# Splitting the expert number 128 by 8 instead of 64 by 16 in a product-key feed-forward stage

### What is the reference?

```python
sim = jnp.einsum('pbnhd,hkpd->pbnhk', q, keys)
s, i = jax.lax.top_k(sim, k)                       # k = 8, of 32 keys, twice
all_scores = sx[..., :, None] + sy[..., None, :]
all_idx = ix[..., :, None] * nk + iy[..., None, :]  # expert number 0..1023
scores, pk = jax.lax.top_k(all_scores, k)
idx = jnp.take_along_axis(all_idx, pk, axis=-1)
o = jnp.einsum('bnd,bnhkd->bnhk', inputs, key_in[idx])
o = gelu(o) * softmax(scores)
return jnp.einsum('bnhk,bnhkd->bnd', o, key_out[idx])
```

### What was edited?

The split becomes 128 high by 8 low values. A token's table then fills all 128 PSUM partitions, so each `place` matmul uses a tile of 64 rows by 128 columns with 16 moving columns in place of 64 by 64 with 32, and the two token tiles of a pair go to banks of their own (three pairs of banks in turn instead of two). A is built in units of 32 tokens, four slots; both one-hots lie in groups of four tokens, so that the values of one token's list stand 4 elements apart and no longer 128. `expert_out` runs over 128 rows and 8 steps in place of 64 rows and 16 steps; `expert_in` with one 128-column tile and 256 moving columns. The number table shrinks from 64 x 128 to 128 x 4 elements.

```diff
-HI, LO = 64, 16
+HI, LO = 128, 8
+PACK = 4
+A_SLOTS = 4
+UNITS = 4 * (OWN // 2)
+RING = 3
-        A = sb("A", [P, 2, HI, P], F16)
-        iota = sb("iota", [P, HI, P], F16)
+        A = sb("A", [P, A_SLOTS, Q32 // PACK, HI, PACK], F16)
+        iota = sb("iota", [P, HI, PACK], F16)
...
-                for l in range(4):
-                    for a in range(2):
-                        last = pe.matmul(PS[HALF * a:HALF * a + HALF, 4 + m % 2, P * l:P * l + P], kinT[:, 4 * lg + l, :],
-                                         ZT[:, P * (2 * p + a):P * (2 * p + a) + P], start=True, stop=True)
+                for l in range(2):
+                    last = pe.matmul(PS[:, 4 + m % 2, 2 * P * l:2 * P * l + 2 * P], kinT[:, 2 * lg + l, :],
+                                     ZT[:, 2 * P * p:2 * P * p + 2 * P], start=True, stop=True)
...
-                wait(pe, a_ok, p + 1)
+                wait(pe, a_ok, n + 1)
                 wait(pe, b_ok, p + 1)
-                wait(pe, pt_ok, n - 1)
+                wait(pe, pt_ok, n - RING + 1)
                 for t in range(Q32):
+                    u, k = divmod(t, PACK)
                     for a in range(2):
-                        u = (t + 16 * a) % Q32
                         r = slice(HALF * a, HALF * a + HALF)
-                        last = pe.matmul(PS[r, 2 * (n % 2) + u // 16, 32 * (u % 16):32 * (u % 16) + 32],
-                                         A[r, p % 2, :, Q32 * gi + u],
-                                         Bm[p % 2].rearrange("p c l t -> p (c l) t")[r, :, Q32 * gi + u],
+                        last = pe.matmul(PS[:, 2 * (n % RING) + a, 2 * LO * t:2 * LO * t + 2 * LO],
+                                         A[r, n % A_SLOTS, u, :, k],
+                                         Bm[p % 2].rearrange("p u c l k -> p u (c l) k")[r, Q32 // PACK * gi + u, :, k],
                                          start=True, stop=True)
...
-                for l in range(LO):
-                    for a in range(2):
-                        r = slice(HALF * a, HALF * a + HALF)
-                        last = pe.matmul(PS[:, 5 + a, 0:D], GG[p][r, l, :], kout[r, l, :], start=(l == 0), stop=(l == LO - 1))
+                for a in range(2):
+                    for l in range(LO):
+                        last = pe.matmul(PS[:, 6 + a, 0:D], GG[p][:, l, a, :], kout[:, l, :], start=(l == 0), stop=(l == LO - 1))
...
-                wait(dve, p_ps, 4 * (p - 1))
-                dve.tensor_tensor(A[:, p % 2], hi16[:, p:p + 1, :].broadcast_to([P, HI, P]), iota,
-                                  ALU.is_equal).then_inc(a_ok, 1)
+                wait(dve, p_ps, n - A_SLOTS + 1)
+                shape = [P, Q32 // PACK, HI, PACK]
+                dve.tensor_tensor(A[:, n % A_SLOTS], of_unit(hi16[:, p], gi).unsqueeze(2).broadcast_to(shape),
+                                  iota.unsqueeze(1).broadcast_to(shape), ALU.is_equal).then_inc(a_ok, 1)
...
             lo_ones(0)
             hi_hots(0)
             lo_hots(0)
+            hi_hots(1)
             split(OG - 1)
-            for p in range(OWN // 2):
-                more = p + 1 < OWN // 2
-                joined(4 * p)
-                if more:
-                    lo_ones(p + 1)
-                weigh(4 * p)
-                joined(4 * p + 1)
-                if more:
-                    hi_hots(p + 1)
-                weigh(4 * p + 1)
-                joined(4 * p + 2)
-                if more:
-                    lo_hots(p + 1)
-                weigh(4 * p + 2)
-                joined(4 * p + 3)
-                weigh(4 * p + 3)
-                if p > 0:
-                    finish(p - 1)
+            hi_hots(2)
+            for n in range(UNITS):
+                p, gi = divmod(n, 4)
+                joined(n)
+                if n + 3 < UNITS:
+                    hi_hots(n + 3)
+                weigh(n)
+                if gi == 0 and p + 1 < OWN // 2:
+                    lo_ones(p + 1)
+                    lo_hots(p + 1)
+                if gi == 3 and p > 0:
+                    finish(p - 1)
             finish(OWN // 2 - 1)
```

More of the change, by code:

```diff
@@ L201, in gated_block @@
         aT = carve([P, P])
-        wfn = A.rearrange("p a v t -> p (a v t)").bitcast(F32)[:, 0:2 * FH * D].rearrange("p (m d) -> p m d", d=D)
-        zcarve, _ = carver(A.rearrange("p a v t -> p (a v t)").bitcast(F32), P * HALF, 2 * FH * D)
+        A32 = A.rearrange("p s u v t -> p (s u v t)").bitcast(F32)
+        wfn = A32[:, 0:2 * FH * D].rearrange("p (m d) -> p m d", d=D)
+        zcarve, _ = carver(A32, P * HALF, 2 * FH * D)
         keyT = zcarve([P, 2, FH, NK])
@@ L237, in gated_block @@
         wFull = carve([P, 2, P])
[L238 to L242, removed]
+        Bm = [carve([P, P // PACK, 2, LO, PACK], F16) for _ in range(2)]
+        oh = carve([P, P // PACK, LO, PACK], F16)
+        GG = [carve([P, LO, 2, P]) for _ in range(OWN // 2)]
+        p2 = [carve([P, LO, 2, Q32]) for _ in range(2)]
+        Pt = [carve([P, LO, 2, Q32]) for _ in range(2)]
         yb = [carve([P, 2, D]) for _ in range(2)]
@@ L279, in gated_block, with placed, placed_both, of_unit @@
         y_out = [sem(f"y_out{n}") for n in range(2)]
-        def placed(gi, part):
-            two = PS[:, 2 * (gi % 2):2 * (gi % 2) + 2, :].rearrange("p b n -> p (b n)")
-            return two.rearrange("p (t c l) -> p c l t", c=2, l=LO)[:, part]
+        def placed(n, a, part):
+            return PS[:, 2 * (n % RING) + a, :].rearrange("p (t c l) -> p c t l", c=2, l=LO)[:, part]
+        def placed_both(n, part, order):
+            two = PS[:, 2 * (n % RING):2 * (n % RING) + 2, :]
+            return two.rearrange(f"p a (t c l) -> p c {order}", c=2, l=LO)[:, part]
+        def of_unit(ap, gi):
+            return ap[:, Q32 * gi:Q32 * gi + Q32].rearrange("p (u k) -> p u k", k=PACK)
         def wo_place(i):
@@ L299, in z_stats_at @@
             return g + 3, G4
-        TABLE_PIECES = 8
+        TABLE_PIECES = 1
         LN_STEPS = 11
@@ L428, in _ @@
                     sp.dma_start(kinT, key_in_T).then_inc(in_e, 16)
-                    for a in range(2):
-                        sp.dma_start(kout[HI * a:HI * a + HI], key_out.rearrange("(p l) d -> p l d", l=LO)).then_inc(in_e, 16)
+                    sp.dma_start(kout, key_out.rearrange("(p l) d -> p l d", l=LO)).then_inc(in_e, 16)
             def store(p, j, par):
@@ L545, in number_table @@
                     v = slice((g - 2) * HI // TABLE_PIECES, (g - 1) * HI // TABLE_PIECES)
-                    pool.iota(iota[:, v], pattern=[[1, HI // TABLE_PIECES], [0, P]], base=v.start, channel_multiplier=0,
+                    pool.iota(iota[:, v], pattern=[[1, HI // TABLE_PIECES], [0, PACK]], base=v.start, channel_multiplier=0,
                               allow_small_or_imprecise_dtypes=True).then_inc(iota_ok, 1)
@@ L799, in gelu @@
                 wait(act, o_ps, m + 1)
-                act.activation(GG[m // 4][:, 4 * (m % 4):4 * (m % 4) + 4].rearrange("p l t -> p (l t)"), PS[:, 4 + m % 2, :],
+                act.activation(GG[m // 4][:, 2 * (m % 4):2 * (m % 4) + 2].rearrange("p l a t -> p (l a t)"), PS[:, 4 + m % 2, :],
                                ACT.Gelu).then_inc(gel_sb, 1)
@@ L825, in second_part @@
             def second_part(n):
-                gi = n % 4
                 wait(act, p_ps, n + 1)
                 wait(act, pt_ok, n - 1)
-                act.activation(p2[gi % 2], placed(gi, 1),
+                act.activation(p2[n % 2], placed_both(n, 1, "l a t"),
                                ACT.Copy, scale=1.0 / W2_SCALE).then_inc(p2_sb, 1)
@@ L834, in _ @@
             lists_out(OG - 1)
-            for n in range(4 * (OWN // 2)):
+            for n in range(UNITS):
                 second_part(n)
@@ L999, in expert_in @@
                 if m == 0:
-                    pe.wait_ge(in_e, 48)
+                    pe.wait_ge(in_e, 32)
                 wait(pe, gel_sb, m - 1)
-                for l in range(4):
-                    for a in range(2):
-                        last = pe.matmul(PS[HALF * a:HALF * a + HALF, 4 + m % 2, P * l:P * l + P], kinT[:, 4 * lg + l, :],
-                                         ZT[:, P * (2 * p + a):P * (2 * p + a) + P], start=True, stop=True)
+                for l in range(2):
+                    last = pe.matmul(PS[:, 4 + m % 2, 2 * P * l:2 * P * l + 2 * P], kinT[:, 2 * lg + l, :],
+                                     ZT[:, 2 * P * p:2 * P * p + 2 * P], start=True, stop=True)
                 last.then_inc(o_ps, 1)
@@ L1057, in expert_out @@
                 pe.wait_ge(h_ok, 4 * p + 4)
-                pe.wait_ge(gel_sb, 4 * (OWN // 2))
                 wait(pe, y_ok, p)
-                for l in range(LO):
-                    for a in range(2):
-                        r = slice(HALF * a, HALF * a + HALF)
-                        last = pe.matmul(PS[:, 5 + a, 0:D], GG[p][r, l, :], kout[r, l, :], start=(l == 0), stop=(l == LO - 1))
+                for a in range(2):
```

(36 more changed lines are left out.)

### What did one profiled run look like?

One profiled execution on the slowest core, in us unless ns is written; L12 is line 12 of the kernel. 1 busy time (PEld: TensorE's weight loads), 2 busy tenths in 40 slices (PEclk: granted clock), 3 DMA queues, 4 the chain that ended last, 5 costly groups with the idle time before them and its releaser, 6 DMA issues.

```text
span 480.2 us, 15650 instructions; the slowest of 8 cores (471.1 to 480.2 us)
## 1 busy us (share of the span) xinstructions
PE 394.5 (82%) x5972; PEld 327.5 (68%) x5972; DVE 379.9 (79%) x1309; ACT 279.4 (58%) x561; POOL 232.4 (48%) x502
## 2 busy tenths in 40 slices
PE   1337999999999999999999988859614368999995
PEld 0123787887788778877887777737303358999995
DVE  6345898999999999999989997539999968655611
ACT  2345899999999899999999655326511121010100
POOL 6631648777877877787788521521364400000000
PEclk9985999999999999999999998959955565557576
DMA  6555754645546546445344292000000000000000
GB/s 162 110 114 142 179 129 93 165 126 111 135 116 155 145 95 168 123 101 127 108 114 99 68 227 52 2 1 2 3 1 1 1 1 3 2 14 1 12 3 22
DMA packets 61674, 38.80 MB, mean 81 GB/s; under 512 B 15648, under 2 KB 54560, under 8 KB 61472
## 3 DMA queue, kind: packets, MB, share of 16 engines
q1 hardware_dynamic: 61600, 37.80, 32.4%
HBM read 28.35 MB, written 9.18 MB: 78 GB/s over the span
## 4 chain that ended last, share of the span: by engine, by line
PE 50%; DVE 18%; ACT 15%; issue 9%; DMA 3%; POOL 3%; SPq 1%; ACTq 0%; POOLq 0%; DVEq 0%
PE PS L1049 11%; PE PS L908 8%; PE PS L920 8%; PE PS L1063 5%; ACT AR L756 5%; PE PS L932 4%; DVE AR L1313 4%; ACT AR L699 4%; PE PS L892 3%; ACT AR L751 3%; PE PS L853 3%; PE PS L898 3%; DVE AR L1300 2%; PE PS L861 2%; DVE AR L1269 2%
## 5 line engine op out<-in xcount | busy, mean ns | idle before, releaser
L1194 DVE TENSOR_REDUCE AR<-PS 128x16 f32<-128x1024 f32 x64 | 77.9, 1217 | 18.0 <-PE PS L898 17.9
L751 ACT ACTIVATE AR<-PS 128x512 f32<-128x512 f32 x128 | 70.6, 604 | 30.9 <-PE PS L908 30.1
L1171 DVE TENSOR_TENSOR AR<-PS,AR 128x512 f32<-128x512 f32 x128 | 82.5, 686 | 2.2
L920 PE MATMUL PS<-AR 128*64 128x18 f32 x2048 | 72.1, 213 | 6.7 <-issue 2.2
L756 ACT ACTIVATE AR<-AR 128x512 f32<-128x512 f32 x128 | 73.9, 636 | 0.0
L920 PEld LDWEIGHTS PS<-AR 128*64 128x64 f32 x2048 | 66.0, 138 | 10.9 <-ACT AR L751 5.5
L908 PE MATMUL PS<-idf,AR 128*128 128x128 f32 x512 | 67.6, 276 | 0.0
L1049 PE MATMUL PS<-AR,A 64*64 64x32 f16 x1024 | 57.7, 277 | 7.3 <-DVE AR L1263 6.8
L1049 PEld LDWEIGHTS PS<-AR,A 64*64 64x64 f16 x1024 | 57.0, 200 | 8.1 <-issue 7.7
L908 PEld LDWEIGHTS PS<-idf,AR 128*128 128x128 f32 x512 | 58.8, 143 | 0.1
L499 POOL TENSOR_SCALAR AR<-X,ln_mean,ln_rstd 128x128 f32<-128x128 f32 x114 | 49.9, 449 | 1.7
(11 more groups left out here) (131 smaller groups left out, 774.5 us busy)
## 6 DMA issues: line engine op xcount, KB each, us to landing
AR<-k_d SPq DMA_DIRECT2D x96, 64.0 KB, 3.0
AR<-q_d SPq DMA_DIRECT2D x96, 64.0 KB, 4.8
X<-in_x SPq DMA_DIRECT2D x8, 512.0 KB, 7.4
AR<-in_ctx_T SPq DMA_DIRECT2D x16, 256.0 KB, 5.7
k_d<-AR SPq DMA_DIRECT2D x16, 256.0 KB, 2.6
q_d<-AR SPq DMA_DIRECT2D x16, 256.0 KB, 4.1
AR<-in_mask SPq DMA_DIRECT2D x8, 256.0 KB, 4.8
AR<-kpos_d SPq DMA_DIRECT2D x16, 128.0 KB, 4.7
```

The source lines that it names most:

```text
L751: act.activation(e_sb[:, 512 * n:512 * n + 512], PS[:, 5 + n, :], ACT.Copy).then_inc(e_T_sb, 1)
L920: last = pe.matmul(PS[64 * c:64 * c + 64, 7, 18 * p:18 * p + 18], ET[i % 2][:, p, 64 * c:64 * c + 64], Vt[g % VBUFS][:, t, c, p], start=Tr ...
L1171: dve.tensor_tensor(E[i % 2][:, hs, :], PS[:, 3 + n, :].rearrange("p (h k) -> p h k", k=S), rows(smax[:, hs], S), ALU.subtract).then_inc(s ...
L1194: dve.tensor_reduce(smax, PS[:, 3:5, :].rearrange("p b (h k) -> p (b h) k", k=S), AX.X, ALU.max).then_inc(max_ok, 1)
```

### What were the times without the change?

| what | value |
|---|---|
| time, median of 3 | 482.12 us (481.1 to 483.21) |
| profiled execution: its own time, span of the slowest core | 481.95 us, 480.2 us |
| spans of the 8 cores | 471.1 to 480.2 us |
| PE, DVE, ACT busy | 82%, 79%, 58% of the span |
| first `place` matmul | 389.46 us from the span's start |
| last pair: `finish` on DVE starts | 477.34 us, 0.48 us long |
| `joined`, `weigh` on DVE, one unit | 0.69 us each |
| `second_part` on ACT, one unit | 0.60 us |
| granted TensorE clock in the last eighth of the span, page's tenths | 5, 5, 7, 6 |

### What happened to the run time?

The edit saved 4.8% of the run time.

The changed kernel takes 461.99 us (median of 4), the kernel before 482.66 us in the same comparison. The ratio is 0.952, 95% interval 0.945 to 0.960: faster by 4.8%. (The highest of the four runs, 476 us, was disturbed on one die and is not part of the ratio.) The profiled execution took 463.0 us with a span of 460.9 us; its slowest core is core 2, before it was core 5.

What follows compares the result with a forecast made beforehand. It took TensorE to bound the last 91 us, at 20.8 us a pair. 4.5 us from the start and about 3.5 us from each of four pairs, less 1.5 us for waits, gave 465 us (456 to 478).

Steps and rivals of the forecast that it cites:

- set the pace of the last stage: Last 91 us: TensorE was the bound, at some 20.8 us a pair, while VectorE had only 14 us of work.
- The granted clock: Placing before the change: 56 ns a matmul at clocks of 0.50 and 0.89, so the clock does not limit it.
- the lower bound: Placing after the change: at best 1.85 us for a unit.
- The scores row: Profile row of the scores matmuls on a 64 by 128 tile: 29.4 us for 1024, 29 ns each at full clock.
- the upper end: Placing after the change: 3.65 us for a unit where the clock stays at its lower level.
- nearly even: A pair in the last stage: VectorE needs 16.6 us, TensorE 17.1 us, so a still faster TensorE gains little.
- The first placing: Start of the last stage: shorter first A and Bm operations take about 4.5 us off before the first matmul.
- The sum: Whole kernel: savings at the start and in four pairs, less new waits, 17 us off, giving 465 us.
- The case that came: Last stage: if placing falls to 29 ns a matmul, VectorE sets the end and the kernel takes 458 us.
- The 1.5 us set aside for new waits: Last stage: allowance for new waits between TensorE and VectorE, subtracted from the saving.
- The other side: VectorE building A: runs of four at half rate, 4.4 us a unit, kernel about 492 us; chance of slower 0.07.

### Why was the prediction right, and where it missed?

The measured cause, outright: the kernel became faster because a placing matmul fell from 56.3 ns to 19.1 ns, 57.7 us to 19.6 us for the 1024 of them, and what made it fall is above all that its weights are now read from 4 elements apart and no longer from 128. With the new layout alone, on the old split, a matmul took 31.3 ns and the kernel 466.0 us. With the new split alone, the values left 128 elements apart, a matmul took 63.7 ns and the kernel 510.6 us, 5% longer than before; when there the weights alone are brought to 4 elements apart, a matmul takes 19.4 ns and the kernel 456.6 us.

Point by point:

- TensorE was said to set the pace of the last stage before the change, at 20.8 us for a pair. The trace agrees: it was busy for 82.6 of the 87.9 us from the first placing matmul to the last `finish`.
- The granted clock was said not to limit placing, since two units took the same time at 0.50 and at 0.89. That held: after the change a unit takes 1.24 us at 0.50 and 1.23 us at 1.00.
- Placing was forecast at 1.85 to 3.65 us for a unit, 2.7 us in the mean, from the scores matmuls on a tile of the same width (29 ns each with 64 moving columns). This is the step that missed: it took 1.23 us, below the lower bound. The scores row had four times the moving columns, and the upper end rested on a lower clock, against the very rows that showed no effect of it. TensorE therefore needs about 11 us for a pair of token tiles (four units and 6.2 us for the output) and not 17.1 us.
- The prediction named the layout nowhere as a cause. It read the tile's shape as the reason, from one row that differed from the old placing in tile, columns and step at once: the weights of the scores matmuls too lie 4 elements apart. The tile without the layout made the kernel slower, 510.6 us. That placing became cheap at all was thus forecast for a reason that doesn't hold by itself; the change happened to bring the one that does, and so far the forecast was lucky.
- A was forecast to cost 2.2 us a unit, at the old rate for each element; it takes 2.28 us. VectorE was put at 16.6 us for a pair and takes 15.9 us. That runs of four elements don't slow it is what the Trainium skill says too (VectorE: DVE Perf Modes, What auto-detection actually checks): 16-bit operands with a step of one are enough for two elements in each cycle; the trace agrees, with 4096 elements in 2.28 us in the new layout and 8192 in 4.42 us in the old one.
- The two engines were called nearly even, so that a still faster TensorE would bring little. That is why the total came out right although placing was forecast at twice its time: VectorE sets the pace. Halving the A operation of twelve of the sixteen units showed it directly: the stage fell from about 69 to 55.6 us, and the kernel took 446.6 us.
- The first placing was forecast to start 4.5 us earlier; the time between the first one-hot and the first placing fell by 4.2 us, from 8.8 to 4.6 us.
- The sum: 465 us was forecast, 462.0 us measured. The case that came is the one in which placing takes 29 ns or less and VectorE sets the end. It was put at 458 us, but the prediction's own terms (4.5 us at the start, and 20.8 less 16.6 us for each of four pairs) give 461 us. In the profiled executions 4.2 us came off at the start and 18.9 us in the stage, and the slowest core reached the stage 3.8 us later than the slowest core before, so 19.3 us. The 1.5 us set aside for new waits don't show while units follow one another: VectorE has no gap there.
- The other side, runs of four elements at half of VectorE's rate, did not happen. It was put at 492 us; its own terms (25.4 us for a pair in place of 20.8 us, and 4.5 us off at the start) give 496 us.

What the step does to a read is told by the Trainium skill (SBUF — State Buffer, the note on SBUF "cachelines" in the section Door 1: The DMA port swizzle): memory is read in lines of 16 bytes, and two reads of a line are needed for full speed. Four f16 elements are 8 bytes, two reads of a line; 32 and 128 elements are one. The runs agree in so far as 4 is the cheap step on the wide tile (19.1 ns, against 32.8 ns at 32). By the line alone 32 and 128 would cost the same, but 128 costs 63.7 ns; and 16 moving columns at a step of 128 cost nothing that shows (19.4 ns). The measurement decides: more than the line counts, and on this tile it counts for the weights.

### What carries over to other kernels?

When a matmul is small (a few tens of columns), look at how far apart its weights' values lie before changing its tile: here the step was worth 25 ns of 56 ns on the old tile and 45 ns of 64 ns on the new one, and the better tile was a loss without it. A row from elsewhere in the kernel prices an operation only if tile, columns and step are all the same: the scores matmuls had the tile and the weights' step of the new placing, not its columns, and their 29 ns were still half as much again as its 19.1 ns. And when an operation on the busiest engine shrinks by two thirds, ask at once what the next engine needs: placing lost 38 us and the stage became only 19 us shorter, while TensorE's idle time in it grew from 5.3 to 25.0 us.

### What did the runs show of the hardware that was not expected?

- TensorE's reads can hold up VectorE. With 64 by 128 weights read from 128 elements apart, VectorE's 128 by 512 f32 product took 0.75 us beside the output matmuls and 4.34 us beside placing, on tiles that placing does not use. With 64 by 64 weights at the same step, as before the change, the same operation took 0.69 us throughout. GpSimd had nothing to do in either at that time: its one operation in the stage had ended at 401.6 us, and the product that took 4.34 us started at 442.95 us. The same weights at a step of 32 left that product at 0.69 us. The Trainium skill says of memory (SBUF — State Buffer, SBUF: two separate sides) that TensorE, ScalarE and VectorE's own pair of ports never wait for anyone; this run disagrees, with 50 us of longer operations. What the two engines contend for is not shown.
- The cost of a placing matmul didn't follow the granted clock: 56 ns at 0.50 and at 0.89 before, 31 ns at 0.50 and at 1.00 with the layout alone, 19 ns at both after the change. The Trainium skill (TensorE: Matmul & The Clock Gate, Back-to-back issue gap) gives a matmul of 1 to 64 columns an issue floor of about 25 ns at full clock; here, on tiles that take turns on two halves of the rows, the spacing is 19.1 ns with 16 columns and 16.6 ns on quarter tiles, at a granted clock of 0.50 as well.
- What stays open: why a step of 128 elements costs twice a step of 32; whether on the small tile the fall from 56.3 to 31.3 ns comes from the weights alone; and whether the fall from 31.3 to 16.6 ns there comes from the moving columns or from using four quarters in turn. No run here parts them. The change also moved each pair's output from behind the second to behind the third unit of the next pair, and no run tests that by itself.
